# A Mamba block with a mixture of experts: another order of loads, weights and engines in the front

## The chip, the cores and the metric

One Trainium2 chip, all 8 NeuronCores of it, each with its own program and data. The time of a run is the device time of its slowest core, in microseconds. PE is TensorE, ACT is ScalarE, DVE is VectorE, POOL is GpSimd and SP is SyncE, which only issues DMAs here.

## The reference, cut to what matters

```python
# x: (4, 1024, 128), INNER = 256, 16 states, 4 taps, DT_RANK = 64
xn = layernorm(x); xn = xn * rsqrt(mean(xn**2) + 1e-6) * norm_scale
u, z = split(xn @ in_proj_w + in_proj_b)
u = silu(causal_depthwise_conv(u, conv_kernel) + conv_bias)
dt = clip(softplus((u @ dt_in_w + dt_in_b) @ dt_out_w + biases), 0.001, 0.1)
b, c = tanh(u @ b_proj_w + b_proj_b), tanh(u @ c_proj_w + c_proj_b)
h_t = exp(dt_t * a) * h_(t-1) + dt_t * u_t * b_t        # a = -exp(a_log), 16 states
y = (sum over states of h_t * c_t + d * u) * silu(z)
x = x + layernorm(xn_in + y @ out_proj_w + out_proj_b)  # xn_in is layernorm(x)
x = x + layernorm(mixture of 8 experts, top 2, of layernorm(x))
```

## The kernel before, in words

Each core works on one half (512 tokens) of one of the four sequences. It computes two chunks: BEFORE, the first half of the sequence, of which only the state at its end is needed, and OWN, the half whose output it writes. On cores that own the first half, the carry that comes out of BEFORE is multiplied by zero. Channels lie on the 128 partitions in H = 2 halves of 512 columns each, called h = 0 and h = 1.

Every engine has its own instruction list, written out by hand; engines meet at semaphores, and each list is worked off strictly in order.

**Front.** SP issues six loads in a row (L350 to L355): `x_before`, `x_own`, `first_w` (identity, scales, input projection), `tap_cols` (the convolution taps, repeated on 128 rows in DRAM), `tap_rows`, `rest_w`. DVE takes layer norm statistics of both chunks (`stats`, L859 and L863), POOL makes 1/sqrt out of them (`rstd`, L393), DVE normalizes (L868), PE transposes (L674), ACT copies to SBUF (`take_xnT`, L550). The convolution is done in two ways. For h = 0 of BEFORE, PE projects plainly (L692), ACT adds the bias and the first tap (L557, L559) and DVE adds three shifted taps (`convolve`, L899). For the others the taps are multiplied into four copies `wu` of the projection's weights (L929), and PE adds up four shifted matmuls and one for the biases (`project_u`, L703 and L705). A float32 matmul of 512 columns is two records in the trace. Then ACT takes a tanh (L491), DVE finishes the silu (`silu_u`, L891), PE projects to the rank, b and c rows (`project_rcb`, L714), ACT takes the rank rows (`dtr`, L498) and the tanh of b and c (L500). SP stores b to DRAM and reads it back onto all 128 partitions (`b_bc`).

**dt stage.** PE projects dt (L720). ACT and DVE clip and exponentiate per half: `bound_dt` (L509), `exp_dt` (L513), `clip_dt` (L905), `squares_dt` (L519, L520), `exp_times` (L910), `dt_of` (L915). A DVE scan sums dt over the later tokens (`later_of`, L948), once per half. DVE multiplies dt by u (`dtu`, L957 and L961); the second half of that is copied by ACT to PSUM as `DTU1` (L582).

**Share loop.** For each of 16 states ACT computes two exponentials of `later` (`reach`, L590), POOL forms `dtu * b` (even states half of it, L452; odd states all of it, L455), DVE the other half for even states (`product_of_half`, L985), and DVE sums the product of both over the tokens, two instructions per state (the "shares", L999). `reach` of state s waits for the shares of s-2. Between them, at fixed states, stand the OWN chunk's pieces of the same pipeline (`OWN_PIECES`); the tanh of OWN h = 0 and 1 stand behind `reach` of states 0 and 1. After the loop come OWN's scans, then the output projection and the experts.

`keep_clock(n, bank)` issues n bf16 matmuls on zeros (L680), whose result nobody reads.

Of the kernel before, what the change touches and what calls it, by code (L numbers as in the profile page):

```python
# [59 lines left out]
def mamba_moe(nc, x_before, x_own, first_w, tap_cols, tap_rows, rest_w, w1, w2, out, taps, states, n_exp, inner, d_ff):  # L60
# [25 lines left out]
    WARM = 14  # L86
# [5 lines left out]
    with ExitStack() as ctx:  # L92
# [12 lines left out]
        convk = sb("convk", taps * inner)  # L105
# [55 lines left out]

        u_plain = hs[:, 0:T + HALO]
# [4 lines left out]
        def two(name, per_token, tokens=SUB):  # L167
# [3 lines left out]
        g = [convk[:, H * AT[j]:H * AT[j] + SW[j]] for j in range(SUBS)]  # L171
# [26 lines left out]
        first_loaded, cols_loaded, rows_loaded, rest_loaded, experts_loaded = (  # L198
            sem(n) for n in ("first_loaded", "cols_loaded", "rows_loaded", "rest_loaded", "experts_loaded"))
# [3 lines left out]
        zeroed, onehot_ready = sem("zeroed"), sem("onehot_ready")  # L203
# [14 lines left out]
        warm_ready, last_open = sem("warm_ready"), sem("last_open")  # L218
# [129 lines left out]
        @block.sync  # L348
        def _(sp):
            sp.dma_start(tiles(xt[0][:, :]), x_c[0]).then_inc(x_loaded[0], 16)  # L350
            sp.dma_start(tiles(xt[1][:, :]), x_c[1]).then_inc(x_loaded[1], 16)
            sp.dma_start(fw[:, :], first_w).then_inc(first_loaded, 16)
            sp.dma_start(convk[:, :], tap_cols).then_inc(cols_loaded, 16)
            sp.dma_start(trow[0:taps + 1, :], tap_rows).then_inc(rows_loaded, 16)
            sp.dma_start(rw[:, :], rest_w).then_inc(rest_loaded, 16)  # L355
            for c in range(2):

                sp.wait_ge(bc_taken, c + 1)
                sp.dma_start(b_rows[c], bcT[c][B_AT:B_AT + states, :]).then_inc(b_stored[c], 16)
# [16 lines left out]

        @block.gpsimd
        def _(pool):
# [27 lines left out]
            gp.memset(zeros[:, :], 0.0).then_inc(warm_ready, 1)  # L406
            gp.memset(c3[0:B_AT, :], 0.0)
# [5 lines left out]
            gp.memset(no_carry[:, :], 0.0)  # L413
# [14 lines left out]
            gp.tensor_scalar(rest("w_rcb"), rest("w_rcb"), 0.5, 1.0, ALU.mult, ALU.mult).then_inc(w_ready, 1)  # L428
# [52 lines left out]
        def _(act):  # L481
# [69 lines left out]

            act.wait_ge(first_loaded, 16)
# [14 lines left out]
            act.wait_ge(a_exp, 1)  # L567
            ac.activation(rest("a_log"), rest("a_log"), ACT.Copy, scale=-1.0).then_inc(a_ready, 1)
            ac.activation(onehot[:, :].rearrange("p (s m) -> p s m", s=states),
                          rest("pick").unsqueeze(2).to_broadcast([P, states, P]), ACT.Copy).then_inc(onehot_ready, 1)  # L570
# [66 lines left out]
            for n in range(STEPS):  # L637
                j, s = divmod(n, states)
                if n < SLOTS:
                    act.wait_ge(share_done, shares_under(n))  # L640
                if 2 <= n < states:
                    act.wait_ge(scan_done, n - 1)
                if n == 1:
                    act.wait_ge(z_taken, H)
                    act.wait_ge(db_vector, len(VECTOR_HALF))
                if n == states:
                    act.wait_ge(last_open, 1)
                if n < 2:
# [205 lines left out]
        def _(dve):  # L854
# [71 lines left out]
            normalize_x(BEFORE)  # L926
            dve.wait_ge(cols_loaded, 16)
            for k in range(taps):
                last = ve.scalar_tensor_tensor(wu[:, k * inner:(k + 1) * inner], first("win", 0, inner), first("nscale"),  # L929
                                               convk[:, k * inner:(k + 1) * inner], ALU.mult, ALU.mult)  # L930
            last.then_inc(wu_ready, 1)
# [28 lines left out]

            ve.tensor_tensor(half(dtu[BEFORE], 1), half(dt, 1), half(u2[BEFORE], 1), ALU.mult).then_inc(dtu_ready, 1)  # L961
# [256 lines left out]
```

## Time and profile before

| | |
|---|---|
| median of 3 runs | 171.39 us (171.08 to 171.65) |
| profiled execution | 171.73 us |
| spans of its cores | 167.4 to 169.4 us, the longest on core 7 |
| what lies outside the longest span | 2.33 us |
| busy on the page: DVE, PE, ACT, POOL | 79%, 70%, 55%, 54% |

Spans run from a core's first instruction to its last. A row of the timeline has start and duration in us, engine, line, operation and tile, and in brackets the idle time ahead of it with what ended it; "x8" is a run of eight. Durations of pipelined rows overlap a little: the next row on an engine often starts some 0.08 us before the last has ended.

### The profile page before, as it was taken

What the parts mean: (1) busy time and instruction counts of PE and PEld (TensorE: products, weight loads), DVE (VectorE), ACT (ScalarE), POOL (GpSimd) and SP (SyncE); (2) the same over time, 40 slices, a digit from 0 to 9 for tenths busy, and PEclk for the clock granted to TensorE, in tenths of its full rate; (3) what the DMA queues carried; (4) which work ended last, traced back from release to release, by engine and by line L of the source; (5) the groups of instructions that cost most, each with busy time, mean ns of one, the idle gap of its engine ahead of it and who ended that gap; (6) DMA issues with size and microseconds to landing.
All of it is one profiled execution on the core that took longest, in us unless ns stands there. A gap on an engine that the chain in (4) does not pass through costs nothing.

```text
span 169.1 us, 2624 instructions; the slowest of 8 cores (167.4 to 169.4 us)
## 1 busy us (share of the span) xinstructions
PE 117.7 (70%) x508; PEld 71.5 (42%) x508; DVE 133.6 (79%) x295; ACT 93.5 (55%) x221; POOL 90.8 (54%) x94
## 2 busy tenths in 40 slices
PE   5749999972791004017677677895798989999970
PEld 2224433320220001005456446675356667778970
DVE  0843633979987899999999999999999895755742
ACT  0053489366899997775647745559206823333320
POOL 4454030159999969999977789100349200110082
PEclk9975999998555555555555555569999999999998
DMA  3930004999956950610000000000000000000002
GB/s 108 209 142 0 0 3 62 272 324 283 327 242 139 382 225 0 203 47 0 0 0 0 2 0 0 4 2 0 0 2 2 4 0 2 0 4 0 0 2 62
DMA packets 3849, 12.91 MB, mean 76 GB/s; under 512 B 341, under 2 KB 1877, under 8 KB 2810
## 3 DMA queue, kind: packets, MB, share of 16 engines
q1 hardware_dynamic: 3834, 12.75, 24.8%
q14 instruction: 11, 0.09, 0.2%
q8 instruction: 4, 0.07, 0.2%
HBM read 12.43 MB, written 0.33 MB: 75 GB/s over the span
## 4 chain that ended last, share of the span: by engine, by line
PE 32%; issue 21%; DVE 20%; ACT 18%; DMA 4%; DVEq 1%; ACTq 1%; SPq 1%; POOLq 0%; POOL 0%
PE Y L674 8%; PE G L831 8%; PE HT L819 7%; DVE hs L1016 6%; DVE hc L1026 5%; DMA fw<-first_w 4%; ACT Y L590 4%; PE G L703 3%; ACT G L590 2%; DVE early L948 1%; DVE db L999 1%; ACT CB L590 1%; PE G L743 1%; PE G L692 1%; ACT e_x L509 1%
## 5 line engine op out<-in xcount | busy, mean ns | idle before, releaser
L674 PE MATMUL Y<-fw,hc 128*128 128x128 f32 x128 | 29.4, 379 | 14.1 <-DVE hc L1026 14.0
L674 PEld LDWEIGHTS Y<-fw,hc 128*128 128x128 f32 x128 | 21.9, 199 | 24.6 <-issue 23.9
L474 POOL TENSOR_TENSOR db<-dtu,b_bc 128x768 f32<-128x768 f32 x16 | 29.1, 1852 | 4.3 <-DVE hs L1016 3.9
L455 POOL TENSOR_TENSOR db<-dtu,b_bc 128x1024 f32<-128x1024 f32 x8 | 19.6, 2452 | 3.4 <-DVE dtu L961 1.8
L831 PE MATMUL G<-w_sb,hT 128*128 128x128 f32 x128 | 17.4, 279 | 0.3 <-ACT hT L625 0.3
L819 PE MATMUL HT<-xn1T,w_sb 128*128 128x384 f32 (+1 forms) x64 | 16.9, 386 | 0.0
L831 PEld LDWEIGHTS G<-w_sb,hT 128*128 128x128 f32 x128 | 15.7, 191 | 1.0 <-issue 0.4
L387 POOL TENSOR_SCALAR rs_r<-mv_r 128x3 f32<-128x3 f32 (+1 forms) x2 | 0.6, 282 | 28.8 <-DVE mv_r L863 28.8
L452 POOL TENSOR_TENSOR db<-dtu,b_bc 128x512 f32<-128x512 f32 x8 | 10.2, 1274 | 8.4 <-DMA b_bc<-b_rows 8.4
L629 ACT ACTIVATE hT<-HT 128x384 f32<-128x384 f32 x16 | 7.7, 489 | 11.9 <-PE HT L819 11.9
L1016 DVE TENSOR_TENSOR_SCAN hs<-HT,db 128x770 f32<-128x770 f32 x8 | 14.0, 1754 | 0.0
L1016 DVE TENSOR_TENSOR_SCAN hs<-G,db 128x770 f32<-128x770 f32 x8 | 14.0, 1750 | 0.0
L590 ACT ACTIVATE Y<-early,rw 128x512 f32<-128x512 f32 x16 | 10.4, 681 | 5.1 <-DVE early L948 4.4
L743 PE MATMUL G<-xnT,fw 128*128 128x512 f32 x4 | 4.1, 1132 | 12.6 <-ACT th L536 12.6
L474 POOL TENSOR_TENSOR db_last<-dtu,b_bc 128x256 f32<-128x256 f32 x16 | 12.6, 826 | 0.0
L654 ACT ACTIVATE carry<-hs 128x2 f32<-128x2 f32 x16 | 3.3, 204 | 16.3 <-DVE hs L1016 16.3
L1016 DVE TENSOR_TENSOR_SCAN hs<-early,db_last 128x258 f32<-128x258 f32 x16 | 12.1, 762 | 0.1
L1109 DVE SCALAR_TENSOR_TENSOR acc<-G,comb,acc 128x128 f32<-128x128 f32 x28 | 8.5, 346 | 3.8 <-PE G L831 3.8
L999 DVE SCALAR_TENSOR_TENSOR db<-Y,db 128x512 f32<-128x512 f32 x16 | 10.4, 686 | 0.7 <-ACT Y L590 0.6
L663 ACT ACTIVATE early<-dt,rw 128x128 f32<-128x128 f32 x32 | 10.9, 392 | 0.0
L819 PEld LDWEIGHTS HT<-xn1T,w_sb 128*128 128x128 f32 x64 | 9.7, 191 | 2.6 <-issue 0.2
L1026 DVE TENSOR_TENSOR hc<-hs,CB 128x768 f32<-128x768 f32 (+1 forms) x16 | 10.6, 663 | 0.1
(174 smaller groups left out, 258.6 us busy)
## 6 DMA issues: line engine op xcount, KB each, us to landing
b_bc<-b_rows SPq DMA_DIRECT2D x6, 1024.0 KB, 9.1
b_bc<-b_rows SPq DMA_DIRECT2D x4, 512.0 KB, 6.2
w_sb<-w SPq DMA_DIRECT2D x2, 1024.0 KB, 19.2
rw<-rest_w SPq DMA_DIRECT2D x1, 513.5 KB, 8.6
convk<-tap_cols SPq DMA_DIRECT2D x1, 512.0 KB, 8.1
fw<-first_w SPq DMA_DIRECT2D x1, 327.0 KB, 7.0
xt<-x_before SPq DMA_DIRECT2D x1, 256.0 KB, 3.1
xt<-x_own SPq DMA_DIRECT2D x1, 256.0 KB, 4.2
```

The costliest lines, as they stand in the source:

```text
L452: last = gp.tensor_tensor(half(big(db, s), 0), half(dtu[BEFORE], 0), b_bc[:, s * T:(s + 1) * T], ALU.mult)
L455: last = gp.tensor_tensor(halves(big(db, s)), halves(dtu[BEFORE][:, :]), b_bc[:, s * T:(s + 1) * T].unsqueeze(1).to_broadcast([P, H, T]), ...
L474: gp.tensor_tensor(halves(flat_db(n))[:, :, 1:], of_sub(dtu[OWN], j), part(b_bc[:, s * T:(s + 1) * T], j).unsqueeze(1).to_broadcast([P, H, ...
L590: last = ac.activation(reach(s, h), later[:, h * (T + 1):h * (T + 1) + T], ACT.Exp, scale=rest("a_log", h * states + s, 1))
L663: last = ac.activation(halves(flat_decay(n))[:, h, 1:], part(half(dt, h), j), ACT.Exp, scale=rest("a_log", h * states + s, 1))
L674: return mm(dst, src, first("ident"), start=start, stop=stop, is_transpose=True)
L819: mm(hidden(j, e, k), w1_sb[:, e * d_ff + k * P:e * d_ff + (k + 1) * P], xn1T[j][:, :], start=True, stop=True).then_inc(w1_done, 1)
L831: last = mm(tile(EO[n % 2], t), tile(hT[n % 2][:, k * SUB[j]:(k + 1) * SUB[j]], t), w2_sb[:, (e * FH + k) * P:(e * FH + k + 1) * P], start ...
L999: last = ve.scalar_tensor_tensor(half(big(db, s), h), reach(s, h), 1.0, half(big(db, s), h), ALU.mult, ALU.mult, accum_out=carry[:, s * H ...
L1016: ve.tensor_tensor_scan(flat_hs(n), flat_decay(n), flat_db(n), 0.0, ALU.mult, ALU.add).then_inc(scan_done, 1)
L1026: ve.tensor_tensor(halves(product(n)), halves(flat_hs(n))[:, :, 1:], CB[n % 2][:, 0:SUB[j]].unsqueeze(1).to_broadcast([P, H, SUB[j]]), ALU ...
L1109: last = ve.scalar_tensor_tensor(tile(acc[j], t), y, weight, tile(acc[j], t), ALU.mult, ALU.add)
```

## The change

The loads come in the order `x_before`, `tap_line`, `tap_rows`, `first_w`, `x_own`, `rest_w`. The taps are loaded as one row (`tap_line`, 4 KB) in place of 128 (`tap_cols`, 512 KB), and two float32 matmuls of PE with a row of ones spread them into PSUM. ACT issues a tanh of zeros ahead of its first wait for a load. DVE makes two of the four tap weights ahead of the normalization and two behind it, now reading the taps from PSUM. The scaling of `w_rcb` moves from POOL to ACT; POOL's other scalings of weights now wait for the end of `convolve`. On ACT the one-hot table, `w_rcb` and the negated `a_log` come ahead of the first tanh, `take_xnT(OWN)` comes late in the dt stage. DVE's and ACT's order in the dt stage changes. dt of BEFORE h = 1 is written to PSUM and read there; its product with u is written straight to `DTU1` by DVE and then copied by ACT to SBUF for POOL. The scans take `zeros` (bf16) as second operand in place of dt. Of the dummy matmuls, 14 at the start (`WARM`) become 6, and the later ones are spread differently. DVE's statistics of OWN, which stood ahead of everything else, now stand behind the tap weights.

```diff
@@ sync
             sp.dma_start(tiles(xt[0][:, :]), x_c[0]).then_inc(x_loaded[0], 16)
+            sp.dma_start(tap_row, tap_line).then_inc(line_loaded, 16)
+            sp.dma_start(trow[0:taps + 1, :], tap_rows).then_inc(rows_loaded, 16)
+            sp.dma_start(fw[:, :], first_w).then_inc(first_loaded, 16)
             sp.dma_start(tiles(xt[1][:, :]), x_c[1]).then_inc(x_loaded[1], 16)
-            sp.dma_start(fw[:, :], first_w).then_inc(first_loaded, 16)
-            sp.dma_start(convk[:, :], tap_cols).then_inc(cols_loaded, 16)
-            sp.dma_start(trow[0:taps + 1, :], tap_rows).then_inc(rows_loaded, 16)
@@ gpsimd
+            gp.memset(tap_ones, 1.0).then_inc(ones_ready, 1)
...
             pool.wait_ge(rest_loaded, 16)
-            gp.tensor_scalar(rest("w_rcb"), rest("w_rcb"), 0.5, 1.0, ALU.mult, ALU.mult).then_inc(w_ready, 1)
+            pool.wait_ge(conv_done, 1)
@@ scalar
+            act.wait_ge(warm_ready, 1)
+            ac.activation(no_carry[:, :], zeros[:, 0:H], ACT.Tanh).then_inc(table_loaded, 1)
...
             ac.activation(rest("a_log"), rest("a_log"), ACT.Exp).then_inc(a_exp, 1)
+            ac.activation(rest("w_rcb"), rest("w_rcb"), ACT.Copy, scale=0.5).then_inc(w_ready, 1)
+            ac.activation(onehot[:, :].rearrange("p (s m) -> p s m", s=states),
+                          rest("pick").unsqueeze(2).to_broadcast([P, states, P]), ACT.Copy).then_inc(onehot_ready, 1)
+            act.wait_ge(a_exp, 1)
+            ac.activation(rest("a_log"), rest("a_log"), ACT.Copy, scale=-1.0).then_inc(a_ready, 1)
             for h in range(H):
                 u_half(BEFORE, h)
-            take_xnT(OWN)
...
             projections(BEFORE)
             bound_dt(BEFORE, 0)
             exp_dt(BEFORE, 0)
             bound_dt(BEFORE, 1)
+            squares_dt(BEFORE, 0)
             exp_dt(BEFORE, 1)
-            for h in range(H):
-                squares_dt(BEFORE, h)
+            take_xnT(OWN)
+            squares_dt(BEFORE, 1)
             act.wait_ge(a_ready, 1)
-            def dtu_to_psum():
-                act.wait_ge(dtu_ready, 1)
-                ac.activation(DTU1, half(dtu[BEFORE], 1), ACT.Copy).then_inc(dtu_second, 1)
+            def dtu_to_sbuf():
+                act.wait_ge(dtu_second, 1)
+                act.wait_ge(db_vector, 1)
+                ac.activation(half(dtu[BEFORE], 1), DTU1, ACT.Copy).then_inc(dtu_ready, 1)
@@ tensor
-            keep_clock(WARM, half(Y, 1))
+            keep_clock(6, half(Y, 1))
+            pe.wait_ge(line_loaded, 16)
+            pe.wait_ge(ones_ready, 1)
+            for k in range(0, taps * inner, T):
+                last = mm(HT[:, k:k + T], tap_ones, tap_row[:, k:k + T], start=True, stop=True)
+            last.then_inc(taps_spread, 1)
+            keep_clock(2, half(Y, 1))
             transpose_x(BEFORE)
+            keep_clock(2, half(Y, 1))
             project_u_plain()
             project_u(BEFORE, 1)
-            transpose_x(OWN)
             keep_clock(2, half(Y, 1))
             project_rcb(BEFORE)
-            keep_clock(4, half(Y, 1))
+            keep_clock(2, half(Y, 1))
             project_dt(BEFORE)
+            transpose_x(OWN)
+            keep_clock(6, half(HT, 0))
             for h in range(H):
                 project_u(OWN, h)
@@ vector
-            normalize_x(BEFORE)
-            dve.wait_ge(cols_loaded, 16)
...
+            stats_x(BEFORE)
             dve.wait_ge(rows_loaded, 16)
...
+            dve.wait_ge(taps_spread, 1)
+            dve.wait_ge(first_loaded, 16)
+            tap_weights(0)
+            tap_weights(1)
+            normalize_x(BEFORE)
+            tap_weights(2)
+            tap_weights(3).then_inc(wu_ready, 1)
+            stats_x(OWN)
             dve.wait_ge(zeroed, 1)
             convolve()
-            normalize_x(OWN)
             for h in range(H):
                 silu_u(BEFORE, h)
+            normalize_x(OWN)
...
-                ve.tensor_tensor_scan(later[:, ...], half(dt, h), half(dt, h), 0.0, ALU.add, ALU.max)
+                ve.tensor_tensor_scan(later[:, ...], dt_at(BEFORE, h), zeros[:, :], 0.0, ALU.add, ALU.max)
             clip_dt(BEFORE, 0)
-            clip_dt(BEFORE, 1)
             exp_times(BEFORE, 0)
             dt_of(BEFORE, 0)
+            clip_dt(BEFORE, 1)
+            later_of(0)
             exp_times(BEFORE, 1)
-            later_of(0)
...
             dt_of(BEFORE, 1)
             later_of(1)
-            ve.tensor_tensor(half(dtu[BEFORE], 1), half(dt, 1), half(u2[BEFORE], 1), ALU.mult).then_inc(dtu_ready, 1)
+            ve.tensor_tensor(DTU1, dt_at(BEFORE, 1), half(u2[BEFORE], 1), ALU.mult).then_inc(dtu_second, 1)
@@ product_of_half
+                if s:
+                    dve.wait_ge(dtu_ready, 1)
```

`dt_at(c, h)` is `half(GA, 1)`, a PSUM bank, for BEFORE h = 1, and `half(dt, h)` otherwise. `tap_weights(k)` is the old L929 with the PSUM bank HT in place of `convk`.

## Rows read from the trace of the kernel before

**Rows 1.** Spans and mean granted clock, two of the eight cores.
```profile
core 2: 167.4 us, clock 0.771
core 7: 169.4 us, clock 0.762
```

**Rows 2.** Timeline of ACT's L498 on core 2, then core 7.
```profile
21.30 0.67 ACT L498 ACTIVATE dtr<-G,rw 64x512 f32<-64x512 f32 x1
23.26 0.67 ACT L498 ACTIVATE dtr<-G,rw 64x512 f32<-64x512 f32 x1
```

**Rows 3.** Timeline of core 7, the front.
```profile
4.34 0.87 DVE L859 BATCH_NORM_STATS2 st_x<-xt 128x6 f32<-128x128 f32 x4 [4.34 <-DMA xt<-x_before]
...
7.39 1.08 DVE L868 TENSOR_SCALAR zf<-xt,mv_x,rs_x 128x128 f32<-128x128 f32 x4
...
8.22 1.28 ACT L553 ACT_TABLE_LOAD   x1 [8.22 <-DMA fw<-first_w]
8.22 1.74 POOL L393 TENSOR_TENSOR rs_x<-rs_x,neg_half 128x8 f32<-128x8 f32 x1
...
10.54 2.04 PE L692 MATMUL G<-xnT,hc 128*128 128x512 f32 x2 [1.43 <-ACT xnT L550]
...
11.28 1.67 DVE L929 SCALAR_TENSOR_TENSOR zs<-fw,convk 128x256 f32<-128x256 f32 x4 [2.81 <-DMA convk<-tap_cols]
...
12.84 0.41 POOL L428 TENSOR_SCALAR rw<-rw 128x256 f32<-128x256 f32 x1 [1.53 <-DMA rw<-rest_w]
...
13.87 5.25 PE L703 MATMUL G<-xnT,zs 128*128 128x512 f32 x8 [1.28 <-DVE cbias L933]
14.44 2.46 DVE L899 SCALAR_TENSOR_TENSOR hc<-hs,fw,hc 128x512 f32<-128x512 f32 x3 [0.93 <-ACT hc L559]
...
20.27 0.60 ACT L491 ACTIVATE th<-G 128x512 f32<-128x512 f32 x1 [2.65 <-PE G L705]
...
21.46 1.90 ACT L569 ACTIVATE onehot<-rw 128x2048 bf16<-128x2048 f32 x1
```

**Rows 4.** Timeline of PE, the dummy matmuls of core 7.
```profile
1.73 5.68 PE L680 MATMUL Y<-zeros 128*128 128x512 bf16 x14 [1.73 <-POOL zeros L406]
```

**Rows 5.** The same on core 0, with what followed.
```profile
1.73 4.88 PE L680 MATMUL Y<-zeros 128*128 128x512 bf16 x14 [1.73 <-POOL zeros L406]
8.87 1.09 PE L674 MATMUL G<-fw,zf 128*128 128x128 f32 x4 [2.26 <-DMA fw<-first_w]
```

**Rows 6.** Core 0 by stretch: engines' busy us, then PEclk, DMA share, GB/s.
```profile
8.00:9.00 1.00, 0.13 (x1) 0.16 (x2) 0.13 (x1) 0.30 (x1) 1.00 (x1) 0.80 0.97 311
```

**Rows 7.** Timeline of core 7, dt stage and first shares.
```profile
25.32 0.69 ACT L509 ACTIVATE e_x<-G,hi_dt 128x512 f32<-128x512 f32 x1 [0.68 <-PE G L720]
25.96 3.70 PE L703 MATMUL HT<-xnT,zs 128*128 128x512 f32 x8
...
31.01 1.22 DVE L948 TENSOR_TENSOR_SCAN early<-dt 128x512 f32<-128x512 f32 x1
...
33.32 1.26 POOL L452 TENSOR_TENSOR db<-dtu,b_bc 128x512 f32<-128x512 f32 x1 [8.52 <-DMA b_bc<-b_rows]
33.51 2.15 DVE L948 TENSOR_TENSOR_SCAN early<-dt 128x512 f32<-128x512 f32 x1
...
36.39 2.35 POOL L455 TENSOR_TENSOR db<-dtu,b_bc 128x1024 f32<-128x1024 f32 x1 [1.81 <-DVE dtu L961]
...
38.01 0.69 DVE L999 SCALAR_TENSOR_TENSOR db<-Y,db 128x512 f32<-128x512 f32 x1 [0.17 <-DVE db L985]
38.61 0.58 ACT L491 ACTIVATE th<-HT 128x512 f32<-128x512 f32 x1
...
39.47 1.30 ACT L590 ACTIVATE Y<-early,rw 128x512 f32<-128x512 f32 x2 [0.28 <-DVE db L999]
...
43.70 1.30 ACT L590 ACTIVATE Y<-early,rw 128x512 f32<-128x512 f32 x2 [0.52 <-DVE db L999]
```

**Rows 8.** Core 7 by stretch, columns PE, PEld, DVE, ACT, POOL, PEclk, DMA, GB/s.
```profile
50.00:60.00 10.00, 1.51 (x2) 0.00 (x0) 8.22 (x21) 9.97 (x17) 10.00 (x7) 0.50 0.66 206
```

More of the change, by code:

```diff
@@ L57, in columns, with mamba_moe @@
     return place(first), place(rest)
-def mamba_moe(nc, x_before, x_own, first_w, tap_cols, tap_rows, rest_w, w1, w2, out, taps, states, n_exp, inner, d_ff):
+def mamba_moe(nc, x_before, x_own, first_w, tap_line, tap_rows, rest_w, w1, w2, out, taps, states, n_exp, inner, d_ff):
     d_model = x_own.shape[1]
@@ L85, in mamba_moe @@
     KEEP = (8, 16)
-    WARM = 14
     b_rows = nc.dram_tensor("b_rows", (2, states, T), F32, kind="Internal").ap()
@@ L104, in mamba_moe @@
         rw = sb("rw", rest_n)
-        convk = sb("convk", taps * inner)
+        gates = sb("gates", W)
         trow = sb("trow", 2 * inner + 2 * T)
@@ L159, in mamba_moe @@
         hc = sb("hc", HC * SW[0])
+        tap_row, tap_ones = gates[0:1, 0:taps * inner], c_rest[0:1, 0:P]
         u_plain = hs[:, 0:T + HALO]
@@ L170, in mamba_moe @@
         ysb = [trow[:, H * AT[j]:H * AT[j] + SW[j]] for j in range(SUBS)]
-        g = [convk[:, H * AT[j]:H * AT[j] + SW[j]] for j in range(SUBS)]
+        g = [gates[:, H * AT[j]:H * AT[j] + SW[j]] for j in range(SUBS)]
         r, x1, xn1T, acc = (two(n, 1) for n in ("r", "x1", "xn1T", "acc"))
@@ L197, in mamba_moe @@
         x_loaded = [sem(f"x_loaded{c}") for c in range(2)]
-        first_loaded, cols_loaded, rows_loaded, rest_loaded, experts_loaded = (
-            sem(n) for n in ("first_loaded", "cols_loaded", "rows_loaded", "rest_loaded", "experts_loaded"))
+        first_loaded, line_loaded, rows_loaded, rest_loaded, experts_loaded = (
+            sem(n) for n in ("first_loaded", "line_loaded", "rows_loaded", "rest_loaded", "experts_loaded"))
         wplain_ready, u_plain_done, u_plain_taken, tap_done, conv_step, conv_done = (
@@ L202, in mamba_moe @@
                              "conv_done"))
-        zeroed, onehot_ready = sem("zeroed"), sem("onehot_ready")
+        zeroed, onehot_ready, taps_spread = sem("zeroed"), sem("onehot_ready"), sem("taps_spread")
         wu_ready, cbias_ready, bias_ready, w_ready, wz_ready = (
@@ L217, in mamba_moe @@
         c_high, c_left, c_mids, c_split = (sem(n) for n in ("c_high", "c_left", "c_mids", "c_split"))
-        warm_ready, last_open = sem("warm_ready"), sem("last_open")
+        ones_ready = sem("ones_ready")
+        warm_ready, table_loaded, last_open = sem("warm_ready"), sem("table_loaded"), sem("last_open")
         z_done, z_taken, zs2_ready, ud_ready = (sem(n) for n in ("z_done", "z_taken", "zs2_ready", "ud_ready"))
@@ L317, in square_of, with dt_at @@
             return half(sq1, h) if c == BEFORE else half(GU[OWN], h)
+        def dt_at(c, h):
+            return half(GA, 1) if c == BEFORE and h == 1 else half(dt, h)
         def u_before_tanh(c, h):
@@ L412, in _ @@
             gp.memset(act_const[:, 2:3], ln_hi)
-            gp.memset(no_carry[:, :], 0.0)
             gp.memset(u_plain[:, T:T + HALO], 0.0)
@@ L563, in _ @@
             ac.activation(rest("a_log"), rest("a_log"), ACT.Exp).then_inc(a_exp, 1)
+            ac.activation(rest("w_rcb"), rest("w_rcb"), ACT.Copy, scale=0.5).then_inc(w_ready, 1)
[3 more added lines that the diff above has]
+            ac.activation(rest("a_log"), rest("a_log"), ACT.Copy, scale=-1.0).then_inc(a_ready, 1)
             for h in range(H):
                 u_half(BEFORE, h)
-            take_xnT(OWN)
[L567 to L570, printed above, removed]
             projections(BEFORE)
@@ L574, in _ @@
             bound_dt(BEFORE, 1)
+            squares_dt(BEFORE, 0)
             exp_dt(BEFORE, 1)
-            for h in range(H):
-                squares_dt(BEFORE, h)
+            take_xnT(OWN)
+            squares_dt(BEFORE, 1)
             act.wait_ge(a_ready, 1)
-            def dtu_to_psum():
-                act.wait_ge(dtu_ready, 1)
-                ac.activation(DTU1, half(dtu[BEFORE], 1), ACT.Copy).then_inc(dtu_second, 1)
+            act.wait_ge(xnT_taken, 2)
+            def dtu_to_sbuf():
+                act.wait_ge(dtu_second, 1)
+                act.wait_ge(db_vector, 1)
+                ac.activation(half(dtu[BEFORE], 1), DTU1, ACT.Copy).then_inc(dtu_ready, 1)
             for s in range(states):
@@ L593, in _ @@
                 if s == 0:
-                    dtu_to_psum()
+                    dtu_to_sbuf()
                 for at, piece in OWN_PIECES:
@@ L648, in _ @@
                 if n < 2:
+                    act.wait_ge(table_loaded, 1)
                     ac.activation(halves(flat_decay(n))[:, :, 0:1], no_carry[:, :].unsqueeze(2), ACT.Copy)
@@ L914, in dt_of, with stats_x @@
                 dve.wait_ge(e_square, 2 * (H * c + h) + 2)
-                ve.scalar_tensor_tensor(half(dt, h), half(sq2, h), k2, square_of(c, h), ALU.add, ALU.mult).then_inc(dt_ready, 1)
-            for c in range(2):
+                ve.scalar_tensor_tensor(dt_at(c, h), half(sq2, h), k2, square_of(c, h), ALU.add, ALU.mult).then_inc(dt_ready, 1)
+            def stats_x(c):
                 dve.wait_ge(x_loaded[c], 16)
@@ L924, in normalize_x, with tap_weights @@
                 normalize("x", c, TT, lambda t: tile(xn[c], t), lambda t: tile(xt[c], t), TT, xn_ready)
-            normalize_x(BEFORE)
-            dve.wait_ge(cols_loaded, 16)
[L928 to L931, printed above, removed]
+            def tap_weights(k):
+                return ve.scalar_tensor_tensor(wu[:, k * inner:(k + 1) * inner], HT[:, k * inner:(k + 1) * inner],
+                                               first("nscale"), first("win", 0, inner), ALU.mult, ALU.mult)
+            stats_x(BEFORE)
             dve.wait_ge(rows_loaded, 16)
@@ L947, in later_of @@
                 dve.wait_ge(dt_ready, h + 1)
-                ve.tensor_tensor_scan(later[:, h * (T + 1) + 1:(h + 1) * (T + 1)], half(dt, h), half(dt, h),
+                ve.tensor_tensor_scan(later[:, h * (T + 1) + 1:(h + 1) * (T + 1)], dt_at(BEFORE, h), zeros[:, :],
                                       0.0, ALU.add, ALU.max).then_inc(later_ready, 1)
             clip_dt(BEFORE, 0)
-            clip_dt(BEFORE, 1)
             exp_times(BEFORE, 0)
             dt_of(BEFORE, 0)
+            clip_dt(BEFORE, 1)
+            later_of(0)
             exp_times(BEFORE, 1)
-            later_of(0)
             ve.tensor_tensor(half(dtu[BEFORE], 0), half(dt, 0), half(u2[BEFORE], 0), ALU.mult).then_inc(dtu_first, 1)
@@ L1185 @@
                    by_channel(conv_k.T), by_channel(attn("conv_bias"))]
-    tap_cols = np.repeat(conv_k.reshape(1, -1), P, 0)
     rest_parts = [by_channel(w_rcb), bias_rcb, by_channel(attn("dt_out_b")), by_channel(attn("dt_bias")),
@@ L1209 @@
             "first_w": np.ascontiguousarray(np.concatenate(first_parts + [has_before], 1)),
-            "tap_cols": np.ascontiguousarray(tap_cols),
+            "tap_line": np.ascontiguousarray(conv_k.reshape(1, -1)),
             "tap_rows": np.ascontiguousarray(np.concatenate([tap_w, seen.reshape(taps + 1, -1)], 1)),
```

## Prediction

> **What bounds the kernel now.** I began with the spans of all cores, then read when each core reaches one fixed point near the end of the front, ACT's copy `dtr`. Core 2 is there at 21.30 us and ends at 167.4, core 7 at 23.26 and ends at 169.4 [rows 1, 2]: 1.96 us there are 2.0 us at the end. Behind that point both take 146.1 us, and the other six lie within 0.2 of that. So the front is on the path in full, and what is taken off the slowest core's `dtr` comes off the time, as long as the work behind it stays as it is. Next I read the timeline of core 7. The reader is to see a chain of single steps, each waiting for another engine: load, table, transpose, copy, weights, matmuls, tanh, silu [rows 3]. The last and longest of them is `project_u(BEFORE, 1)`: PE starts it at 13.87 behind weights that waited for the 512 KB of taps at 11.28, and its first eight records take 5.25 us where the same eight take 3.70 later on [rows 3, 7]. Then the dt stage: the second scan takes 2.15 us, the first 1.22 [rows 7]. Last, the stretches: between 50 and 60 us ACT is busy for 9.97 of 10 us, POOL for 10.00, DVE for 8.22 [rows 8].
>
> **The front, part by part**, for the slowest core.
>
> *Loads.* Before, 256 KB had landed at 4.34 and the first weights, behind 839 KB in all, at 8.22 [rows 3]: 583 KB in 3.88 us, 150 KB per us. Now 361 KB follow `x_before`, or 2.4 us: the first weights land at 6.75. `rest_w` was behind 1,894 KB at 12.84 and is now behind 1,386; the taps, behind 1,351 KB, landed at 11.28, so I put it at 11.4, before ACT needs it at 13.4.
>
> *Table.* Its 1.28 us [rows 3] stood between the load and the copy of the transposes. ACT has nothing else to do before 4 us, so it is now free. Without that cover it is 1.28.
>
> *Spread.* This is new: two matmuls, four records. A record of 512 float32 columns costs 3.70 / 8 = 0.46 us at full clock [rows 7], twice that at half. The bounds are 1.85 and 3.7. The first dummies run at half clock, although the granted clock is written as full: 14 of them took 5.68 us, 0.41 each, on core 7, and 4.88 on core 0 [rows 4, 5], whose PE must have sped up earlier. Six dummies last till 4.2; the line lands behind `x_before`, not before 4.4, say 4.5. The end is at 6.4 by the lower bound and 8.2 by the upper. The slowest core is one that speeds up late, as core 7, so I take 7.8.
>
> *DVE.* Two tap weights at 1.67 / 4 = 0.42 us [rows 3] stand ahead of the normalization: 8.65. That takes 1.08: 9.75, where it was 8.47. This step is 1.3 us later than before. But before, the copy behind it had to wait for the table. The other two weights are done at 10.6.
>
> *PE and ACT.* Last transpose 9.95, copy till 10.6 (0.6 us, as a tanh [rows 3]), then the plain projection, which from its start to that of `convolve` took 14.44 - 10.54 = 3.90 us at half clock [rows 3]; at full clock its two records give back 0.9, so 3.0: `convolve` starts at 13.65, takes 2.46, and the tanh of h = 0 begins at 16.2. `project_u(BEFORE, 1)` is ten records of 0.46 behind the plain one: from 11.6 to 16.1. Both halves now arrive together. ACT's moved work lies between 13.4 and 16.2: the one-hot table 1.90 [rows 3] and three small instructions, of which POOL's form of one took 0.41 [rows 3], 2.8 us in all: covered. Without that cover each us of it would be a us of the path. The tanh of h = 1 begins at 16.8, was 20.27 [rows 3].
>
> *To `dtr`.* Tanh 0.60, silu 0.69 (as the share [rows 7]) and two records with their drain 1.15 give 2.5. Before it was 2.99 (20.27 to 23.26), because the one-hot table ended only at 23.36 [rows 3]. New `dtr`: 19.3, so **3.9 us** earlier. POOL now waits for `conv_done` before it scales `wout`; the scalings and the sum behind them (`x0b`) end some 8 us before POOL's first product can start, so this costs nothing.
>
> **The dt stage.** Let S be the start of the first `bound_dt`, 25.32 [rows 7], 2.06 behind `dtr`. The second scan began at S + 8.19 and the first share at S + 12.69. In the new order, with the same durations: first scan S + 4.8 to 6.0, second part of dt S + 7.1 to 7.8, second scan from S + 7.9. It overlapped POOL's product (33.32 to 34.58) by 1.07 us and was 0.93 longer than its twin [rows 7]. Reading PSUM and bf16 zeros, it lies between 1.22 (the overlap no longer hurts) and 2.15. I take 1.22, since POOL's own product is as long as ever beside DVE instructions that read PSUM. Then `DTU1` is one DVE instruction instead of one of DVE and one of ACT, and the first share begins at S + 10.6, 2.1 us earlier.
>
> The Trainium skill (SBUF - State Buffer, two separate sides) says that a DVE instruction with two SBUF inputs and a GpSimd instruction that reads SBUF exclude each other for a whole instruction. By that rule too the second scan would be 1.22.
>
> Not all of this lives. POOL's product of state 1 now waits for the copy behind `product_of_half(0)`: S + 11.3, was 36.39 = S + 11.07 [rows 7]. And `project_u(OWN)` starts behind `take_xnT(OWN)` at S + 4.7, not at 25.96 = S + 0.64; with 4.7 us for each half its second is done at S + 14.1. The tanh of OWN h = 1 needs it, was at 38.61 = S + 13.3, and `reach` of state 2 is queued behind it: S + 14.7, was 39.47 = S + 14.15 [rows 7]. Half a us late, but `reach` of states 2 to 4 then waited for shares, which are ahead now: state 4 comes at S + 17.4, was 43.70 = S + 18.4 [rows 7]. From there ACT is the full engine [rows 8], so **1.0 us** is what stays.
>
> **Sum**: 171.73 - 3.9 - 1.0 = 166.8 for the profiled execution. It lies 0.34 above the median of the runs, so **166.5**. The mechanism's own range is 165.0 (spread at its lower bound) to 167.5.
>
> **Rivals.**
>
> *The clock falls ahead of `project_u(OWN)`.* Core 0's PE was idle for 2.26 us behind its dummies, and its clock fell during it (0.80 between 8 and 9 us) [rows 5, 6]. In the new order PE's transposes and six dummies end at S + 2.65 and it then idles for 2.05 us until S + 4.7. If some core falls there, `project_u(OWN)` loses what `project_u(BEFORE, 1)` lost, 5.25 - 3.70 = 1.55 us [rows 3, 7], or a little more; ACT waits for it one for one: 168.1 to 168.4. For it: eight cores, and the slowest counts. Against it: six dummies stand just ahead. Chance 0.25.
>
> *The front stays at half clock.* One-row matmuls may not keep the clock. Spread till 8.2, plain projection at 0.9 a record, `project_u(BEFORE, 1)` at half for its first third: `dtr` at 21.4, 168.6. Against it: PE has next to no idle time between 1.7 and 8 us. Chance 0.12.
>
> *POOL holds up `convolve`.* `rstd` of OWN, whose power takes 1.74 us [rows 3], now begins behind the late statistics at about 12.4 and ends at 14.2, inside `convolve`, which starts at 13.65 and reads SBUF twice. If they exclude each other as the scan and POOL's product did, the tanh of h = 0 and all behind it come 0.6 later: 167.1. The page named above has this as a rule; the scan's row is the trace's only sign of it. Chance 0.12.
>
> *Slower.* If PE stayed at half clock through all of `project_u(OWN)`, its 20 records would take 18.5 in place of 9.2 us, tanh and `reach` behind it would be 9 us late, and the kernel would take 166.5 + 8.5 = 175. It decides from 4.9 us of lateness on, where all that was won is gone. Chance 0.06.
>
> *The loads don't get faster* (small ones cost as much as the big one did): weights at 8.2, all 0.4 later than the spread allows: 166.9, inside the forecast's range.
>
> **How the numbers follow.** The forecast has 0.45. With 0.25, 0.12, 0.12 and 0.06 for the others all is given out. The range 165.0 to 168.9 takes in all but the slower one and the tails of each. All cases but that one are faster by more than 0.3% (0.5 us, about what a measurement of this kernel can tell from no change): faster 0.91, same 0.03, slower 0.06.
>
> **What would show it.** In the new profile: first weights at 6.8; spread ended by 7.8; first tap weight waits for PE, not for a load; `dtr` of the slowest core at 19.3 and span minus `dtr` at 145.1; a second scan of 1.22 us; first share 12.7 us behind `dtr` (14.75 before); `project_u(OWN)` in 9.4 us. The prediction is wrong if `dtr` does not move by 3 us, or if span minus `dtr` grows.

## The result, and the profile after

The changed kernel is slower. Before: 171.41 us (median of 4, 171.08 to 171.65). Changed: 173.36 and 173.20 us, ratio 1.0111, 95% interval 1.0081 to 1.0140. Forecast was 166.5. In the changed kernel's other runs, the profiled one among them, some cores show a granted clock of 0.81 where the others show 1.00 (median of all runs: 178.58 us), so times of whole runs, spans and ratios are given here and below only for runs and cores without it, the undisturbed ones, which in this profile are cores 2, 3, 6 and 7.

The 1.1% rest on two runs and one batch. In later batches the kernel before took 170.3 to 173.9 us, so a loss of 1.1% is near what it varies by itself. The 6.8 us between forecast and result are far outside that.

The spans of those cores, from the view of all cores:

```profile
core 2: 168.7 us, clock 0.768
core 3: 170.9 us, clock 0.780
...
core 6: 170.2 us, clock 0.789
core 7: 167.3 us, clock 0.797
```

A core like core 3 sets the time (the longest spans of the two runs compared were 170.7 and 170.4), and core 7 shows what the change does where the clock stays up once it has come up. I take both through the same rows as before. First the front of core 7, timeline:

```profile
1.73 2.72 PE L691 MATMUL Y<-zeros 128*128 128x512 bf16 x6 [1.73 <-POOL zeros L411]
...
4.38 3.78 PE L739 MATMUL HT<-gates,c_rest 1*128 1x512 f32 x4
...
8.33 0.88 DVE L946 SCALAR_TENSOR_TENSOR zs<-HT,fw 128x256 f32<-128x256 f32 x2 [2.56 <-PE HT L739]
9.12 1.11 DVE L887 TENSOR_SCALAR zf<-xt,mv_x,rs_x 128x128 f32<-128x128 f32 x4
...
11.66 2.05 PE L703 MATMUL G<-xnT,hc 128*128 128x512 f32 x2
...
13.04 1.64 POOL L398 TENSOR_TENSOR rs_x<-rs_x,neg_half 128x8 f32<-128x8 f32 x1
...
13.50 3.88 PE L714 MATMUL G<-xnT,zs 128*128 128x512 f32 x8
...
15.56 2.46 DVE L918 SCALAR_TENSOR_TENSOR hc<-hs,fw,hc 128x512 f32<-128x512 f32 x3 [3.28 <-ACT hc L566]
...
18.12 0.63 ACT L496 ACTIVATE th<-hc 128x512 f32<-128x512 f32 x1 [0.32 <-DVE hc L918]
...
18.66 0.58 ACT L496 ACTIVATE th<-G 128x512 f32<-128x512 f32 x1
...
18.73 0.48 POOL L437 TENSOR_SCALAR fw<-fw 128x256 f32<-128x256 f32 x1
18.86 0.89 DVE L910 SCALAR_TENSOR_TENSOR early<-th,hc 128x512 f32<-128x512 f32 x1 [0.83 <-ACT th L496]
...
19.89 1.96 PE L725 MATMUL G<-early,rw 128*128 128x512 f32 x4 [0.92 <-DVE early L910]
...
21.95 0.68 ACT L503 ACTIVATE dtr<-G,rw 64x512 f32<-64x512 f32 x1 [2.71 <-PE G L725]
```

The spread takes 3.78 us, half clock throughout, and PE is still at half clock at 11.66, ten us after its first matmul: 2.05 us for the plain projection. The tanh of h = 1 is 1.6 us earlier than in [rows 3], but `dtr` only 1.3 us earlier than in [rows 2].

Not every core is like that. On cores 0 and 2 PE ran most of the spread at full clock (1.98 and 2.31 us), and was back at half clock for the transposes and the plain projection. Core 2, timeline of PE:

```profile
4.38 2.31 PE L739 MATMUL HT<-gates,c_rest 1*128 1x512 f32 x4
6.61 0.60 PE L691 MATMUL Y<-zeros 128*128 128x512 bf16 x2
8.13 1.21 PE L685 MATMUL G<-fw,zf 128*128 128x128 f32 x4 [0.92 <-DVE zf L887]
...
10.19 1.94 PE L703 MATMUL G<-xnT,hc 128*128 128x512 f32 x2
```

Core 3, timeline of PE and `dtr`:

```profile
18.65 0.60 PE L691 MATMUL Y<-zeros 128*128 128x512 bf16 x2
20.41 3.41 PE L725 MATMUL G<-early,rw 128*128 128x512 f32 x4 [1.16 <-DVE early L910]
...
23.92 0.68 ACT L503 ACTIVATE dtr<-G,rw 64x512 f32<-64x512 f32 x1 [4.17 <-PE G L725]
...
30.80 5.37 PE L714 MATMUL HT<-xnT,zs 128*128 128x512 f32 x8 [2.21 <-ACT xnT L555]
...
37.15 3.70 PE L714 MATMUL HT<-xnT,zs 128*128 128x512 f32 x8
...
42.05 0.60 ACT L496 ACTIVATE th<-HT 128x512 f32<-128x512 f32 x1 [2.83 <-PE HT L716]
```

and its clock (columns as in [rows 8]; PEclk is the third figure from the right, 1.00 for full clock and 0.50 for half):

```profile
12.00:14.00 2.00, 2.00 (x3) 0.84 (x3) 0.86 (x7) 0.21 (x1) 0.66 (x3) 1.00 0.00 0
20.00:22.00 2.00, 1.59 (x3) 0.72 (x4) 1.96 (x7) 0.00 (x0) 0.00 (x0) 0.69 0.00 0
22.00:24.00 2.00, 2.00 (x4) 0.55 (x3) 1.19 (x5) 0.08 (x1) 0.19 (x1) 0.50 0.01 4
26.00:28.00 2.00, 2.00 (x11) 0.89 (x10) 0.40 (x1) 1.91 (x3) 0.00 (x0) 1.00 0.06 16
30.00:32.00 2.00, 1.20 (x2) 0.65 (x3) 2.00 (x4) 1.61 (x4) 0.00 (x0) 0.75 0.89 135
32.00:34.00 2.00, 2.00 (x3) 0.68 (x2) 1.90 (x4) 0.84 (x2) 0.00 (x0) 0.50 1.05 324
```

The clock falls twice, each time behind an idle stretch of PE: 1.16 us ahead of `project_rcb` (which then takes 3.41 us, 1.96 on core 7) and 2.21 us ahead of `project_u(OWN)` (5.37 us for eight records, 3.70 in [rows 7]). Before, the granted clock of every core was 1.00 from 18 to 38 us. In this profile the second fall happened on cores 0, 2, 3 and 6, the first on 1, 2, 3 and 6, which are just the cores on which PE had been idle for 1.15 or 1.16 us (0.33 to 0.92 on the others). Behind the second, ACT waits 2.83 us for OWN's h = 1.

So core 3 is 23.92 + 147.0 = 170.9, where the slowest core before was 23.26 + 146.1 = 169.4. The remaining 0.4 us of the difference of 1.9 lies outside the spans: 2.66 and 2.80 us now, 2.33 before (2.1 to 2.7 in later runs of the kernel before).

The dt stage did what was forecast. Core 7, timeline, against [rows 7]:

```profile
28.78 1.22 DVE L974 TENSOR_TENSOR_SCAN early<-dt,zeros 128x512 f32<-128x512 f32 x1
...
31.33 1.57 POOL L457 TENSOR_TENSOR db<-dtu,b_bc 128x512 f32<-128x512 f32 x1 [6.76 <-DVE dtu L983]
31.89 1.22 DVE L974 TENSOR_TENSOR_SCAN early<-G,zeros 128x512 f32<-128x512 f32 x1
...
34.74 0.69 DVE L1026 SCALAR_TENSOR_TENSOR db<-Y,db 128x512 f32<-128x512 f32 x1 [0.17 <-DVE db L1012]
```

The first share is 12.8 us behind `dtr`, 14.75 before, 12.7 forecast.

### The profile page after: what moved, and what is told of

It reads as the page before. It is cut to its first block, busy times and chain, and to the rows that moved or that the text cites. A ratio compares the mean times of both kernels' runs of the same rounds, so it can differ in the third digit from the quotient of the medians.

```text
span 174.4 us, 2647 instructions; the slowest of 8 cores (167.3 to 174.4 us)
## 1 busy us (share of the span) xinstructions
PE 125.0 (72%) x510; PEld 78.5 (45%) x512; DVE 132.9 (76%) x295; ACT 94.2 (54%) x223; POOL 90.2 (52%) x93
## 4 chain that ended last, share of the span: by engine, by line
PE 47%; DVE 16%; issue 15%; ACT 14%; DMA 3%; DVEq 1%; ACTq 1%; SPq 1%; POOLq 0%; POOL 0%
PE G L850 10%; PE HT L838 10%; PE Y L685 9%; DVE hs L1043 6%; PE HT L714 5%; DVE hc L1053 4%; ACT Y L600 4%; DMA fw<-first_w 3%; PE HT L691 2%; PE Y L808 2%; PE CB L771 1%; PE HT L716 1%; DVE db L1026 1%; DVE hc L918 1%; ACT G L600 1%
## 5 line engine op out<-in xcount | busy, mean ns | idle before, releaser
L685 PEld LDWEIGHTS Y<-fw,hc 128*128 128x128 f32 x128 | 22.4, 202 | 22.3 <-issue 21.9
L850 PE MATMUL G<-w_sb,hT 128*128 128x128 f32 x128 | 20.2, 310 | 0.2 <-ACT hT L635 0.2
L838 PE MATMUL HT<-xn1T,w_sb 128*128 128x384 f32 (+1 forms) x64 | 20.0, 442 | 0.4 <-ACT xn1T L618 0.4
L850 PEld LDWEIGHTS G<-w_sb,hT 128*128 128x128 f32 x128 | 18.7, 223 | 1.1 <-issue 1.1
L762 PE MATMUL G<-xnT,fw 128*128 128x512 f32 x4 | 3.4, 941 | 14.7 <-ACT th L541 14.7
L838 PEld LDWEIGHTS HT<-xn1T,w_sb 128*128 128x128 f32 x64 | 11.4, 223 | 3.4 <-issue 3.4
L1053 DVE TENSOR_TENSOR hc<-hs,G 128x768 f32<-128x768 f32 (+1 forms) x16 | 10.6, 664 | 0.5 <-PE G L771 0.5
```

Of the source, the lines that this page charges most:

```text
L685: return mm(dst, src, first("ident"), start=start, stop=stop, is_transpose=True)
L838: mm(hidden(j, e, k), w1_sb[:, e * d_ff + k * P:e * d_ff + (k + 1) * P], xn1T[j][:, :], start=True, stop=True).then_inc(w1_done, 1)
L850: last = mm(tile(EO[n % 2], t), tile(hT[n % 2][:, k * SUB[j]:(k + 1) * SUB[j]], t), w2_sb[:, (e * FH + k) * P:(e * FH + k + 1) * P], start ...
L1053: ve.tensor_tensor(halves(product(n)), halves(flat_hs(n))[:, :, 1:], CB[n % 2][:, 0:SUB[j]].unsqueeze(1).to_broadcast([P, H, SUB[j]]), ALU ...
```

## The experiments

Two things were to be told apart. **Clock theory**: the new order leaves PE with too little of the work that keeps its clock up, in three places (the start, ahead of `project_rcb`, ahead of `project_u(OWN)`). **Order theory**: the chain itself (weights ahead of the normalization, OWN's transposes late) costs what the loads win. Each kernel's 8 cores give 8 readings of `dtr`, span and clock; ratios are against runs of the kernel before between them (171.97 us, median of 23, for the first four; 172.63, median of 10, for the others).

**The changed kernel again.**

> The changed kernel unchanged, as the yardstick of the three kernels beside it. Every theory: spans of undisturbed cores are dtr + 145.4 us where TensorE's clock holds ahead of project_u(OWN) and dtr + 147.0 where it falls there; the slowest core near 170.5 us, 173.3 us in all, ratio 1.01 to the kernel before.

On cores 2 to 5, `dtr` came at 21.73 to 23.24 and the span ended 146.9 to 147.0 us behind it; the longest of them was 170.2, near the 170.5 expected. There is no ratio of its own. All four of these cores fell ahead of `project_u(OWN)`, and six of the eight in all, after four of eight in the first profile: with 2.2 us of idle time in front of it, falling there is about as likely as not.

**`filled`: dummies in the idle stretches.**

```diff
             project_u(BEFORE, 1)
-            keep_clock(2, half(Y, 1))
+            keep_clock(6, half(Y, 1))
             project_rcb(BEFORE)
-            keep_clock(2, half(Y, 1))
+            keep_clock(3, half(Y, 1))
             project_dt(BEFORE)
             transpose_x(OWN)
-            keep_clock(6, half(HT, 0))
+            keep_clock(15, half(HT, 0))
```

> The changed kernel with dummy matmuls in PE's three idle stretches behind project_u(BEFORE, 1): 6 in place of 2 ahead of project_rcb, 3 in place of 2 ahead of project_dt, 15 in place of 6 ahead of project_u(OWN). Clock theory: no core's granted clock falls between 14 and 40 us, dtr near 22.0 on every core instead of up to 23.9, span minus dtr 145.4 on every core instead of up to 147.0, so the slowest span falls from about 170.5 to 167.5 and the kernel to 170.2 us (ratio to before 0.993). Rival theory (the serial order itself is the cost: weights ahead of the normalization, OWN's transposes late): dtr and span minus dtr stay as they are, 173.3 us, or get worse by the dummies' own time.

`project_rcb` to `dtr` was 1.97 to 2.06 us on all eight cores (3.4 to 3.7 where the clock had fallen), and span minus `dtr` 145.2 to 145.5 on cores 3, 6 and 7 (146.4 on core 2, whose last part was 1 us longer). Core 3, by stretch:

```profile
20.00:22.00 2.00, 2.00 (x7) 0.96 (x6) 1.78 (x6) 0.00 (x0) 0.00 (x0) 1.00 0.00 0
30.00:32.00 2.00, 2.00 (x6) 0.80 (x5) 2.00 (x4) 1.35 (x3) 0.00 (x0) 1.00 1.03 266
```

The two later falls are gone and so is their price. `dtr` of 20.5 to 22.7 remains late, since the start is as it was. The longest span of these cores was 168.2 (167.5 expected). The forecast of 170.2 us for the whole stays untested, as none of its eight runs (175.75 to 177.86 us) can be compared.

**`own_early`: OWN's transposes and copy early.**

```diff
             project_rcb(BEFORE)
+            transpose_x(OWN)
             keep_clock(2, half(Y, 1))
             project_dt(BEFORE)
-            transpose_x(OWN)
-            keep_clock(6, half(HT, 0))
...
             projections(BEFORE)
+            take_xnT(OWN)
             bound_dt(BEFORE, 0)
...
-            take_xnT(OWN)
```

> The changed kernel with OWN's transposes put right behind project_rcb(BEFORE), take_xnT(OWN) right behind the two copies of projections(BEFORE), and no dummies ahead of project_u(OWN), which then follows project_dt without a gap. Clock theory: the second fall of the clock (28 to 33 us) goes, span minus dtr is 145.0 to 145.4 on every core; dtr stays spread between 21.3 and 23.9; slowest span 169.0, kernel 171.8 us (1.002). Rival theory (the late fall is not caused by the wait for take_xnT(OWN)): span minus dtr still reaches 147 on some cores.

Ratio 1.000 (0.994 to 1.006), runs of 171.2 to 172.2 us. Span minus `dtr` is 145.0 to 145.3 on seven cores and 145.6 on one (145.0 to 145.4 expected), and `dtr` 21.4 to 23.3. Core 6, timeline of PE: the fall ahead of `project_rcb` is still there (3.63), the one ahead of `project_u(OWN)` is not (3.70):

```profile
19.53 3.63 PE L725 MATMUL G<-early,rw 128*128 128x512 f32 x4 [1.17 <-DVE early L909]
...
25.97 3.70 PE L714 MATMUL HT<-xnT,zs 128*128 128x512 f32 x8
```

The wait for a late copy was what let the clock fall in front of `project_u(OWN)`, and moving two steps back wins what dummies won, without them.

**`dt_only`: the new dt stage in the old kernel.** The diff's changes to the dt stage (h = 1's dt in PSUM, the scan against zeros, the products' order) in the kernel before, `take_xnT(OWN)` where it was:

```diff
-            ve.tensor_tensor_scan(..., half(dt, h), half(dt, h), 0.0, ALU.add, ALU.max)
+            ve.tensor_tensor_scan(..., dt_at(BEFORE, h), zeros[:, :], 0.0, ALU.add, ALU.max)
-            ve.tensor_tensor(half(dtu[BEFORE], 1), half(dt, 1), ...).then_inc(dtu_ready, 1)
+            ve.tensor_tensor(DTU1, dt_at(BEFORE, 1), ...).then_inc(dtu_second, 1)
```

> The kernel before with the changed dt stage alone (half of dt and its product with u in PSUM, zeros as second scan operand, new order of ACT and DVE), front and OWN's transposes as before. My sum: second scan 1.22 us instead of 2.15, first share 12.7 us behind dtr instead of 14.75, span minus dtr 146.1 minus 0.7 to 1.2, 170.3 us (0.994). Rival theory (a lead in the share loop is lost to POOL's product of state 1, which now waits for the copy): first share early but span minus dtr 146.0, ratio 0.999 to 1.001.

Ratio 0.997 (0.993 to 1.000), 171.31 us, hardly told from no change (0.994 expected). First share 12.8 us behind `dtr`, span minus `dtr` 144.8 to 145.0 on six cores, 1.1 to 1.3 less than in [rows 1, 2]: my term of 1.0 was right. Two cores (1 and 6) were at 146.0, and they were the slowest ones, so most of the gain did not show in the time; their clock fell once more near 116 us, in the last part, where the others' did not. `own_early`, which is this plus the new front, took as long: with the clock as it was there, the new front was worth nothing.

**`scan_sbuf`: the same with dt of h = 1 in SBUF.**

```diff
-            return half(GA, 1) if c == BEFORE and h == 1 else half(dt, h)
+            return half(dt, h)
```

> The kernel with the changed dt stage alone, but dt of h = 1 in SBUF, so the second scan reads SBUF twice again (dt and the bf16 zeros). Port theory (a DVE instruction with two SBUF inputs and POOL's product exclude each other): second scan 2.1 us instead of 1.22 while POOL's first product runs, first share 0.9 us later behind dtr, 13.7 instead of 12.8. Rival theory (the second scan was slow because it read the same float32 buffer twice, or by its place): 1.22 us as with PSUM.

Both directions of the exclusion showed. On core 2 POOL was first and the scan took 2.10; on core 0 the scan was 0.02 us ahead and POOL's product took 2.26 instead of 1.26, and DVE's next product, which reads SBUF twice here, took 1.70 instead of 0.67. Core 2, then core 0:

```profile
33.07 1.40 POOL L456 TENSOR_TENSOR db<-dtu,b_bc 128x512 f32<-128x512 f32 x1 [8.00 <-DMA b_bc<-b_rows]
33.46 2.10 DVE L953 TENSOR_TENSOR_SCAN early<-dt,zeros 128x512 f32<-128x512 f32 x1
```

```profile
32.33 1.23 DVE L953 TENSOR_TENSOR_SCAN early<-dt,zeros 128x512 f32<-128x512 f32 x1
32.35 2.26 POOL L456 TENSOR_TENSOR db<-dtu,b_bc 128x512 f32<-128x512 f32 x1 [8.40 <-DMA b_bc<-b_rows]
...
33.47 1.70 DVE L966 TENSOR_TENSOR G<-dt,early 128x512 f32<-128x512 f32 x1
```

The first share came 13.7 to 13.8 us behind `dtr` on all eight cores, 0.9 to 1.0 later than in `dt_only`, whichever engine was first: where the scan kept its time, the product behind it lost it. So it is the second SBUF input, not the same buffer read twice. The Trainium skill (SBUF - State Buffer, two separate sides) has it that whichever of the two starts first holds the other off for its whole instruction. These rows agree, in both directions.

**`spread_k128`: the taps spread over all rows.** The other 127 rows are zeros, so the product is the same.

```diff
+            ve.memset(tap_all, 0.0).then_inc(gates_zero, 1)
...
+            sp.wait_ge(gates_zero, 1)
             sp.dma_start(tap_row, tap_line).then_inc(line_loaded, 16)
...
-                last = mm(HT[:, k:k + T], tap_ones, tap_row[:, k:k + T], start=True, stop=True)
+                last = mm(HT[:, k:k + T], tap_ones, tap_all[:, k:k + T], start=True, stop=True)
```

> The changed kernel with the taps spread by matmuls over all 128 rows (127 of them zeros that DVE writes first) in place of one row; the product is the same. One-row theory (matmuls with one row do not bring TensorE's clock up): the clock comes up between 5.5 and 8 us, as behind the 14 dummies of the kernel before, so the plain projection takes 1.1 us instead of 2.05 and the spread up to 1 us less than 3.78; first tap weight 7.5 to 8.4, dtr 1.0 to 2.0 us earlier on most cores (20.0 to 21.5, later where the clock falls ahead of project_rcb). Rival theory (rows do not matter, the gaps between the matmuls do): all as in the changed kernel, plain projection 2.05 us, dtr 21.3 to 23.9.

Timeline of PE, core 3:

```profile
4.38 2.72 PE L740 MATMUL HT<-gates,c_rest 128*128 128x512 f32 x4
...
10.47 1.10 PE L704 MATMUL G<-xnT,hc 128*128 128x512 f32 x2 [0.41 <-ACT xnT L556]
11.40 3.60 PE L715 MATMUL G<-xnT,zs 128*128 128x512 f32 x8
```

Same start, same number of columns, same dummies: but the clock comes up within the spread (2.72 against 3.78), the plain projection takes 1.10 on all eight cores, and `dtr` is at 19.5 to 20.8 where it was 21.3 to 23.9. The rival theory of the gaps does not explain this: PE's idle time ahead of the transposes was longer here (1.02 to 1.57 us) than on cores 2 and 7 of the changed kernel (0.92 and 0.49), and the clock held. The fall ahead of `project_rcb` is gone as well, on all eight cores, behind the same 1.16 us of idle time. The one ahead of `project_u(OWN)` remains on three of the eight (span minus `dtr` 147.4 on cores 2 and 7, 145.6 to 145.8 on cores 0, 3 and 6, which did not fall). The one-row theory holds. There is no time of the whole here either.

**`combo`: the three remedies together.** `spread_k128` and `own_early`, with four dummies ahead of `project_rcb`.

> All remedies in one: taps spread over 128 rows, OWN's transposes right behind project_rcb and its copy behind the two copies of projections(BEFORE), four dummies in place of two ahead of project_rcb. Clock theory: dtr 20.0 to 21.5 on every core, span minus dtr 145.0 to 145.3, slowest span 166.8, 169.3 us (ratio 0.985 to 0.99). Rival theory (the serial front of the changed kernel is no faster than the old one even with the clock up): dtr 21.3 to 23, 171.3 us.

Ratio **0.978** (0.972 to 0.984), runs of 168.06 to 168.66 us. From the view of all cores, its fastest and its slowest:

```profile
core 4: 164.8 us, clock 0.784
core 5: 165.9 us, clock 0.778
```

`dtr` 19.2 to 20.3 (a little earlier than expected), span minus `dtr` 145.5 to 145.6 (0.3 more than the upper end of what I expected). The slowest core is at `dtr` 2.9 us earlier than in the kernel before, though that one lost time to half clock in its own front, which the next kernel takes away.

**`dt_warm`: the old front with dummies.** `dt_only` with two lines more:

```diff
             transpose_x(BEFORE)
+            keep_clock(5, half(Y, 1))
             project_u_plain()
+            keep_clock(7, half(Y, 1))
             project_u(BEFORE, 1)
```

> The kernel with the changed dt stage alone, with dummy matmuls in the two idle stretches of the old front: 5 between transposes and plain projection, 7 between that and project_u(BEFORE, 1). Clock theory: plain projection 1.1 us, first eight records of project_u(BEFORE, 1) 3.7 us instead of 5.25, tanh of h = 1 at 18.3 to 18.8 on most cores, dtr 21.3 or less, slowest span 167.0, 169.8 us (ratio 0.99). Rival (the clock falls anyway, as PE's dummies stop at 7.4 and some first weights land at 9): dtr stays 21.2 to 23.2, 171.2 us.

Ratio 0.984 (0.978 to 0.989), 169.0 to 170.8 us. Core 3, timeline of PE, against the 5.25 of [rows 3]:

```profile
10.57 1.10 PE L697 MATMUL G<-xnT,hc 128*128 128x512 f32 x2 [0.35 <-ACT xnT L554]
11.51 1.67 PE L685 MATMUL Y<-zeros 128*128 128x512 bf16 x7
13.02 3.60 PE L708 MATMUL G<-xnT,zs 128*128 128x512 f32 x8
```

`dtr` was at 20.4 to 22.4 here, against 19.2 to 20.3 in `combo`. So the order theory fell: with the clock up in both, the new front is earlier than the old one, by 2.1 us on the slowest core. In the longest span of a run the medians are 170.4 us before, 167.6 here and 166.2 in `combo`: twelve dummies in the old front, with the dt stage, win 2.8 of the 4.2 us. By the ratios the two are closer, since 1.6 to 1.7 us lie outside the spans here and 2.2 to 2.7 in `combo` and before; no run shows why. On core 2, where the weights landed at 9.2, the five dummies ahead of the plain projection still ran at half clock (2.19 us for them, 1.24 on core 3), the projection began at 12.28 and `dtr` was 22.4: part of my rival there was true as well.

## Why the prediction was wrong

- *The front bounds, one for one.* Right for the kernel before. In the new kernels the span minus `dtr` has two values, one with and one without a fall of the clock behind `dtr` (145.35 and 147.0 in the changed kernel), so the condition that the work behind stays as it is did not hold. Both signs that I had named for a wrong prediction came: `dtr` of the slowest core went from 23.26 to 23.92, and span minus `dtr` grew.
- *Loads.* Half right. The first weights were there at 6.6 on core 7 (forecast 6.75), but at 6.05 to 8.4 over the eight cores, 8.4 on core 3. The spread hid that there, since it ended later still. The table cost nothing any more.
- *Spread until 7.8.* The step that failed first. It ended at 8.2 on core 7, my upper bound, because it ran at half clock throughout, and at 8.9 on core 3, where the line also landed only at 5.1 (forecast 4.5). I had let PE speed up at about 7 us as it did behind 14 dummies, and counted four records of one row as equal to dummies of 128 rows. `spread_k128` shows that they are not, and the clock stayed down for 5 to 6 us more.
- *Plain projection at full clock.* Wrong for the same reason: 2.05 us on core 7, 1.88 on core 3, up to 0.9 more. With the late spread, and transposes and two dummies at half clock, `convolve` started at 15.56 and 16.08 (forecast 13.65).
- *Tanh to `dtr` in 2.5 us.* Wrong even at full clock: 3.3, in `combo` too. I had counted two records behind the second silu, but both halves now arrive together, so all four stand behind the first; that silu took 0.89 on every core instead of 0.69, beside POOL's scalings, which the new wait for `conv_done` had put just there. I had costed that wait at nothing.
- *No fall ahead of `project_rcb`.* I did not see this one. 3.4 to 3.7 us instead of 2.05 from its start to `dtr` on half of the cores.
- *Fall ahead of `project_u(OWN)`.* This was a rival with a chance of 0.25, priced at 1.6 to 1.9 us. Its price was right (147.0 against 145.35, 1.6 us). Its chance was not: it came on 4, 6 and 3 of 8 cores in three profiles, and one core is enough. I had called six dummies in front of a 2.05 us gap evidence against it.
- *The half-clock front* was a rival too (0.12): the right cause with too small a price. It had `dtr` at 21.4, where core 7 had 21.95 without a fall, and core 3, with one, 23.92. No case of mine had this and the second fall together, and the two together are the result: `dtr` at 23.9 in place of 19.3, and 147.0 in place of 145.1.
- *dt stage, 1.0 us.* The second scan and the first share came as forecast. The gain behind `dtr` was 1.1 to 1.3 us alone (0.1 on two cores), 0.8 within the change where the clock held, 0.5 in `combo`.
- *`convolve` held up by POOL's power.* Not tested by the change: on core 7 the power had ended at 14.68, before `convolve` began at 15.56. In `combo` they overlap by 0.2 us, and `convolve` took 2.46 us as before.

Added up for core 3 against the forecast, `dtr` is 4.6 us late: 2.4 up to the tanh of h = 1, 0.8 for the steps from there to `dtr`, 1.5 for the first fall. Behind `dtr` 1.9 us are missing, 1.6 of them the second fall. The forecast's gain in the front could be had but for 1 us: with the clock up, `combo`'s slowest core is at `dtr` at 20.3, and 0.8 of that 1.0 us is the step from tanh to `dtr`.

So it was the clock that took back the gain of the new order. With the clock kept up by full-row matmuls and shorter gaps, the same idea gives 168.1 to 168.7 us.

## What to carry to other kernels

Before moving PE's work later or replacing filler, list every stretch in which PE will idle, on all cores and at both clock levels. A fall made `project_rcb` 1.5 us longer (3.41 for 1.96) and `project_u(OWN)` 1.7 us (5.37 for 3.70), and the slowest core decides. Do not count a matmul of one row as filler: here it moved the data and left the clock down, where the same matmul over 128 rows, 127 of them zero, brought it up. Where several cores share the finish, the chance of a fall is that of any core, not of one. And measure a new order against the old one with the same care for the clock: two lines of dummies in the old front won two thirds of what the new front did.

## What the runs showed that I had not expected

- The rows of a matmul made a difference to the clock: four one-row records of 512 columns took 3.78 us and left PE at half clock (next two records 2.05 us); the same with 128 rows, 127 of them zero, took 2.72 us, and the next two 1.10. Where the clock was already up during the one-row spread (cores 0 and 2), it was down again for the plain projection (2.05 and 1.94 us).
- The granted clock of the records reads 1.00 up to the first fall even while matmuls run at half: on core 3 it is 1.00 between 12 and 14 us, where two records of the plain projection took 1.88 in place of 1.10. The spacing of the matmuls is the better witness. The Trainium skill (TensorE: Matmul & The Clock Gate, Part 1) says that the throttled clock is the default and that activity lifts it. The first dummies, 0.41 us each in [rows 4] against 0.24 at full clock in `dt_warm`, agree.
- The length of an idle stretch does not decide alone. 1.15 or 1.16 us was enough for a fall that cost 1.5 us on four cores of the changed kernel, whose clock had come up only some 5 us before (their plain projection took 1.65 to 1.94, the eight records behind it 3.60), and not enough on any core of `spread_k128`, where it had been up since the spread. In `dt_warm` the clock held through 3.16 us ahead of the transposes on core 7 and not through 2.70 on core 2.
- Why some cores' clock falls once more near 116 us, for 1 us, stays open.
